# Shorter opening, tile-by-tile projection and the input added by transposes in an attention and feed-forward layer on eight cores

## The edit

- The row for `spread` becomes a 128-partition tile, zero but for its first partition, multiplied by a 128 x 128 tile of ones.
- Dummies before `spread`: 14 become 12; between it and the key projection: 14 become 5; 5 new ones stand behind the key projection.
- The transposes of the keys come ahead of the queries of pair 0; ScalarE, VectorE (`fold_lo(0)`, `q_low(0)`) and GpSimd (`rope_parts(0)`) take the matching order.
- In the last two turns only tile 0 is projected (pair 0, then pairs 1 to 3); tile 0's other pairs and then all of tile 1 follow the loop.
- The input is no longer loaded a second time; it is added by four transposes of its transposed copy, ahead of the last scores.
- From turn 5 on VectorE makes `o_low` ahead of the maxima.

```diff
-PROJECTED = {NP - 2: [0, 1], NP - 1: [2]}
+PROJECTED = {NP - 2: [0], NP - 1: [1, 2, 3]}
...
-        ones = sb("ones", [1, P])
+        ones = sb("ones", [P, P])
+        row = sb("row", [P, ROW])
...
-            sp.dma_start(x_res[:, :, :], x.rearrange("(t p) c -> p t c", p=P)).then_inc(x_loaded, 16)
...
+            def input_residual():
+
+                pe.wait_ge(q_lo_ready, NP)
+                for t in range(NT):
+                    for c in range(NC):
+                        nc.tensor.matmul(out_ps[t][:, c * P:(c + 1) * P], xt[:, c, t * P:(t + 1) * P], ident[:, :],
+                                         start=(c == 0), stop=False, is_transpose=True)
...
-            keep_busy(14, t_ps[0])
-            pe.wait_ge(line_ready, 1)
-            nc.tensor.matmul(spread_ps[:, 0:LINE - AT_NORM], ones[:, :], line[:, AT_NORM:], start=True, stop=True)\
+            keep_busy(12, t_ps[0])
+            pe.wait_ge(row_ready, 1)
+            nc.tensor.matmul(spread_ps[:, 0:ROW], ones[:, :], row[:, :], start=True, stop=True)\
                 .then_inc(spread_done, 1)
-            keep_busy(14, t_ps[0])
+            keep_busy(5, t_ps[0])
             pe.wait_ge(wkva_loaded, 16)
             pe.wait_ge(xt_loaded, 16)
...
             last.then_inc(ckv_done, 1)
+            keep_busy(5, t_ps[0])
             fold_a(0)
             fold_a(1)
-            queries(0)
             pe.wait_ge(c_ready, 1)
             pe.wait_ge(ident_ready, 1)
...
             last.then_inc(kt_done, 1)
+            queries(0)
             queries(1)
...
                 transposes(s)
+                if s == NP - 3:
+                    input_residual()
...
-                if s == NP - 3:
-                    pe.wait_ge(q_lo_ready, NP)
-                    pe.wait_ge(x_loaded, 16)
-                    for t in range(NT):
-                        residual(out_ps, x_res, t)
-                if s in PROJECTED:
-                    project(PROJECTED[s])
+                project(PROJECTED.get(s, []), [0])
                 values(s)
-            for t in range(NT):
-                project(range(3, NP), [t])
+            project(range(4, NP), [0])
+            project(range(NP), [1])
...
             nc.vector.memset(ones[:, :], 1.0)
+            nc.vector.memset(row[:, :], 0.0).then_inc(row_products, 1)
...
+            nc.vector.tensor_copy(row[0:1, 0:LORA], line[:, AT_NORM:LINE])
...
-            fold_lo(0)
             dve.wait_ge(k_swapped, 1)
...
             last.then_inc(c_ready, 1)
+            fold_lo(0)
             fold_lo(1)
-            q_low(0)
...
+            q_low(0)
             q_low(1)
...
                 pt_copy(s)
+                if s >= NP - 3:
+                    o_low(s - 1)
...
-                if s >= 1:
+                if 1 <= s < NP - 3:
                     o_low(s - 1)
...
-            rope_parts(0)
             pool.wait_ge(msq_ready, 1)
             pool.wait_ge(mhalf_ready, 1)
             nc.gpsimd.tensor_tensor(rms[:, :], msq[:, :], mhalf[:, :], ALU.pow).then_inc(rms_ready, 1)
+            rope_parts(0)
```

More of the change, by code:

```diff
@@ L48, with layer @@
 HALF = ROPE // 2
-AT_SIN, AT_NORM, AT_SAME, AT_SWAP, LINE = ROPE, 2 * ROPE, 2 * ROPE + LORA, 3 * ROPE + LORA, 4 * ROPE + LORA
+AT_SIN, AT_NORM, LINE = ROPE, 2 * ROPE, 2 * ROPE + LORA
+ROW_SAME, ROW_SWAP, ROW = LORA, LORA + ROPE, LORA + 2 * ROPE
 WB_O, WB = 2 * LORA, 2 * LORA + 2 * HID
-def layer(nc, x, xt_in, wkva, line_in, wa, wb, wff, out):
+def layer(nc, xt_in, wkva, line_in, wa, wb, wff, out):
     with ExitStack() as ctx:
@@ L68, in layer @@
         mask = sb("mask", [P, 2 * P])
-        ones = sb("ones", [1, P])
+        ones = sb("ones", [P, P])
         line = sb("line", [1, LINE])
+        row = sb("row", [P, ROW])
         cs_sq = sb("cs_sq", [1, 2 * ROPE])
         cs_prod = sb("cs_prod", [1, ROPE])
-        spread = sb("spread", [P, LINE - AT_NORM])
+        spread = sb("spread", [P, ROW])
         k_raw, k_swap = (sb(n, [P, NT, ROPE]) for n in ("k_raw", "k_swap"))
@@ L83, in layer @@
         ff_hi, ff_lo = (sb(f"ff_{n}", [P, NL + ND, WF], F32R) for n in ("hi", "lo"))
-        x_res = sb("x_res", [P, NT, HID])
         xt = sb("xt", [P, NC, S])
@@ L123, in layer @@
         dn_ps = [o_bank, b_ps]
-        line_loaded, xt_loaded, wkva_loaded, x_loaded = (sem(f"{n}_loaded") for n in ("line", "xt", "wkva", "x"))
+        line_loaded, xt_loaded, wkva_loaded = (sem(f"{n}_loaded") for n in ("line", "xt", "wkva"))
         wa_loaded = [sem(f"wa{s}_loaded") for s in range(NP)]
@@ L132, in layer @@
             sem(f"{n}") for n in ("zeroed", "ident_ready", "mask_ready", "mhalf_ready", "warm_ready"))
-        line_products, line_ready, spread_done, spread_ready, k_swapped = (
-            sem(n) for n in ("line_products", "line_ready", "spread_done", "spread_ready", "k_swapped"))
+        row_products, row_ready, spread_done, spread_ready, k_swapped = (
+            sem(n) for n in ("row_products", "row_ready", "spread_done", "spread_ready", "k_swapped"))
         ckv_done, ckv_ready, ssq_ready, msq_ready, rms_ready, c_ready = (
@@ L474, in gate_up_high @@
                 copy(chunk_of(ff_hi, j), raw_of(j)).then_inc(gu_hi_ready, 1)
-            act.dma_start(line[:, 0:AT_SAME], line_in).then_inc(line_loaded, 16)
+            act.dma_start(line[:, :], line_in).then_inc(line_loaded, 16)
             act.wait_ge(xt_loaded, 16)
@@ L488, in _ @@
             fold_hi(1)
-            q_parts(0)
             act.wait_ge(kt_done, 1)
@@ L492, in _ @@
             copy(kt_hi[:, :], kt_ps[:, 0:S]).then_inc(kt_hi_ready, 1)
+            q_parts(0)
             q_parts(1)
@@ L598, in _ @@
             nc.vector.memset(ones[:, :], 1.0)
+            nc.vector.memset(row[:, :], 0.0).then_inc(row_products, 1)
             dve.wait_ge(line_loaded, 16)
-            tt(cs_sq[:, :], line[:, 0:2 * ROPE], line[:, 0:2 * ROPE], ALU.mult).then_inc(line_products, 1)
-            tt(cs_prod[:, :], line[:, 0:ROPE], line[:, AT_SIN:AT_NORM], ALU.mult).then_inc(line_products, 1)
-            dve.wait_ge(line_products, 2)
+            tt(cs_sq[:, :], line[:, 0:2 * ROPE], line[:, 0:2 * ROPE], ALU.mult).then_inc(row_products, 1)
+            tt(cs_prod[:, :], line[:, 0:ROPE], line[:, AT_SIN:AT_NORM], ALU.mult).then_inc(row_products, 1)
+            dve.wait_ge(row_products, 3)
+            nc.vector.tensor_copy(row[0:1, 0:LORA], line[:, AT_NORM:LINE])
             for k in range(2):
                 at, other = k * HALF, ROPE + (1 - k) * HALF
-                tt(line[:, AT_SAME + at:AT_SAME + at + HALF], cs_sq[:, at:at + HALF], cs_sq[:, other:other + HALF], ALU.add)
+                tt(row[0:1, ROW_SAME + at:ROW_SAME + at + HALF], cs_sq[:, at:at + HALF], cs_sq[:, other:other + HALF],
+                   ALU.add)
             for k in range(2):
-                last = tt(line[:, AT_SWAP + k * HALF:AT_SWAP + (k + 1) * HALF], cs_prod[:, HALF:], cs_prod[:, 0:HALF],
+                last = tt(row[0:1, ROW_SWAP + k * HALF:ROW_SWAP + (k + 1) * HALF], cs_prod[:, HALF:], cs_prod[:, 0:HALF],
                           ALU.subtract)
-            last.then_inc(line_ready, 1)
+            last.then_inc(row_ready, 1)
             dve.wait_ge(xt_hi_ready, 1)
@@ L613, in _ @@
             dve.wait_ge(spread_done, 1)
-            nc.vector.tensor_copy(spread[:, :], spread_ps[:, 0:LINE - AT_NORM]).then_inc(spread_ready, 1)
+            nc.vector.tensor_copy(spread[:, :], spread_ps[:, 0:ROW]).then_inc(spread_ready, 1)
             dve.wait_ge(ssq_ready, 1)
@@ L620, in _ @@
             for k in range(2):
-                swap = spread[:, AT_SWAP - AT_NORM:AT_SWAP - AT_NORM + HALF].unsqueeze(1).broadcast_to([P, NT, HALF])
+                swap = spread[:, ROW_SWAP:ROW_SWAP + HALF].unsqueeze(1).broadcast_to([P, NT, HALF])
                 tt(k_swap[:, :, k * HALF:(k + 1) * HALF], k_raw[:, :, (1 - k) * HALF:(2 - k) * HALF], swap, ALU.mult)
-            same = spread[:, AT_SAME - AT_NORM:AT_SWAP - AT_NORM].unsqueeze(1).broadcast_to([P, NT, ROPE])
+            same = spread[:, ROW_SAME:ROW_SWAP].unsqueeze(1).broadcast_to([P, NT, ROPE])
             tt(ckv[:, :, LORA:P], k_raw[:, :, :], same, ALU.mult).then_inc(k_swapped, 1)
-            fold_lo(0)
             dve.wait_ge(k_swapped, 1)
@@ L790 @@
     for b in range(N_CORES):
-        own = {"x": xs[b], "xt": xs[b].reshape(S, NC, P).transpose(2, 1, 0)}
+        own = {"xt": xs[b].reshape(S, NC, P).transpose(2, 1, 0)}
         cores.append({f"{name}_dram": laid(a) for name, a in {**own, **shared}.items()})
```

## The computation

```python
def attention(x, Wq, Wkva, w_norm, Wkvb, Wo, cos, sin):   # x: 256 x 256 per core, 16 heads
    q_nope, q_pe = split(x @ Wq.T, [128, 64])             # per head
    c, k_pe = split(x @ Wkva.T, [64, 64])                 # shared by the heads
    k_nope, v = split(rms_norm(c, w_norm) @ Wkvb.T, [128, 128])
    q_pe, k_pe = (a * cos + rotate_half(a) * sin for a in (q_pe, k_pe))
    scores = concat(q_nope, q_pe) @ concat(k_nope, k_pe).T * 192 ** -0.5
    return softmax(causal(scores)) @ v, all heads together, @ Wo.T

x = layernorm(x + attention(x, ...))
x = layernorm(x + (silu(x @ w_gate.T) * (x @ w_up.T)) @ w_down.T)     # 256 -> 1024 -> 256
```

## Baseline

| | before |
|---|---|
| median of 3 runs | 89.86 us (89.69 to 89.88) |
| the profiled execution | 89.87 us, span 88.1 us on the slowest core (85.9 to 88.1) |
| PE busy (TensorE matmul) | 81.9 us, 93% |
| PEld busy (weight load) | 73.9 us, 84% |
| DVE / ACT / POOL busy | 53.0 / 44.6 / 34.0 us |
| granted TensorE clock | 1.0 on all cores |
| chain that ended last | PE 75%, ACT 8%, DVE 8% |
| read from HBM | 10.09 MB |

### One profiled run, no edit

The page is one execution under the profiler, slowest core; times in us unless marked ns, Lnnn a source line. Parts: engine busy times, 40 slices in busy tenths (PEclk is TensorE's granted clock), DMA queues, the critical chain, the costliest instruction groups (busy, mean ns, idle before and its releaser), DMA issues.

```text
span 88.1 us, 1850 instructions; the slowest of 8 cores (85.9 to 88.1 us)
## 1 busy us (share of the span) xinstructions
PE 81.9 (93%) x638; PEld 73.9 (84%) x638; DVE 53.0 (60%) x188; ACT 44.6 (51%) x147; POOL 34.0 (39%) x70
## 2 busy tenths in 40 slices
PE   4999999999999999999999999999899999999900
PEld 4979999997996989979798856789788999999800
DVE  2340093548475967859677886773651699884550
ACT  4120245484949795968859796361021344651000
POOL 5005089024578365290702415000289990000220
PEclk9999999999999999999999999999999999999999
DMA  1979988999784964019140600150000000000011
GB/s 54 156 288 319 315 222 189 245 295 335 239 224 126 257 180 155 1 37 283 74 148 1 207 32 0 43 195 7 0 0 0 0 0 7 0 4 0 0 60 60
DMA packets 4027, 10.47 MB, mean 119 GB/s; under 512 B 433, under 2 KB 1074, under 8 KB 4018
## 3 DMA queue, kind: packets, MB, share of 16 engines
q1 hardware_dynamic: 4016, 10.36, 41.4%
q10 hardware_dynamic: 2, 0.00, 0.0%
HBM read 10.09 MB, written 0.26 MB: 118 GB/s over the span
## 4 chain that ended last, share of the span: by engine, by line
PE 75%; ACT 8%; DVE 8%; issue 3%; POOL 1%; POOLq 1%
PE t_ps L253 8%; ACT prob L455 6%; PE t_ps L298 5%; PE a_ps L262 5%; PE o_ps L313 5%; PE b_ps L323 4%; PE q_ps L246 3%; PE q_ps L248 3%; PE q_ps L247 3%; PE s_ps L287 3%; PE s_ps L423 2%; PE t_ps L424 2%; PE s_ps L424 2%; PE t_ps L428 2%; PE s_ps L428 2%
## 5 line engine op out<-in xcount | busy, mean ns | idle before, releaser
L713 POOL TENSOR_SCALAR prob<-prob,rrow 128x128 f32<-128x128 f32 (+1 forms) x32 | 13.2, 430 | 20.6 <-DVE rrow L564 20.5
L455 ACT ACTIVATE prob<-prob,nmax 128x128 f32<-128x128 f32 (+1 forms) x32 | 14.2, 443 | 4.9 <-DVE nmax L557 4.9
L726 POOL TENSOR_TENSOR rstd<-vareps,mhalf 128x1 f32<-128x1 f32 x4 | 2.2, 551 | 20.8 <-DVE vareps L590 20.8
L557 DVE CUSTOM_DVE_ANT_0 prob<-s_ps,mask 128x128 f32<-128x128 f32 (+1 forms) x32 | 9.6, 354 | 0.1
L246 PE MATMUL q_ps<-xt_hi,a_hi 128*128 128x256 f32 x28 | 8.0, 287 | 0.1
L247 PE MATMUL q_ps<-xt_lo,a_hi 128*128 128x256 f32 x28 | 7.9, 282 | 0.0
L248 PE MATMUL q_ps<-xt_hi,a_lo 128*128 128x256 f32 x28 | 7.9, 282 | 0.0
L253 PE MATMUL t_ps<-warm 128*128 128x256 f32 x28 | 6.7, 427 | 1.2 <-DVE warm L597 1.2
L253 PEld LDWEIGHTS t_ps<-warm 128*128 128x128 f32 x28 | 6.1, 328 | 1.6 <-DVE warm L597 1.2
L262 PE MATMUL a_ps<-wa_raw 128*128 128x64 f32 x56 | 7.1, 271 | 0.0
L262 PEld LDWEIGHTS a_ps<-wa_raw 128*128 128x128 f32 x56 | 7.1, 196 | 0.0
(11 more groups left out here) (148 smaller groups left out, 241.5 us busy)
## 6 DMA issues: line engine op xcount, KB each, us to landing
wa_raw<-wa_dram SPq DMA_DIRECT2D x8, 448.0 KB, 6.4
ff_raw<-wff_dram SPq DMA_DIRECT2D x6, 512.0 KB, 5.3
wb_raw<-wb_dram SPq DMA_DIRECT2D x8, 320.0 KB, 4.4
xt<-xt_dram SPq DMA_DIRECT2D x1, 256.0 KB, 3.2
x_res<-x_dram SPq DMA_DIRECT2D x1, 256.0 KB, 4.5
out_dram<-y SPq DMA_DIRECT2D x2, 128.0 KB, 1.9
wkvat<-wkva_dram SPq DMA_DIRECT2D x1, 128.0 KB, 2.0
line<-line_dram ACTq DMA_DIRECT2D x1, 0.8 KB
```

The costliest lines, as they stand in the source:

```text
L455: last = nc.scalar.activation(prob[:, i, h, cols], prob[:, i, h, cols], ACT.Exp, bias=nmax[:, i, h, t:t + 1], scale=-1.0, accum_out=rowsum ...
L557: last = nc.vector.tensor_tensor_reduce(out=prob[:, i, h, cols], in0=s_ps[h][:, cols], in1=mask[:, (1 - t) * P:2 * P], scale=-SCALE, scala ...
L713: last = nc.gpsimd.tensor_scalar(prob[:, i, h, cols], prob[:, i, h, cols], rrow[:, i, h, t:t + 1], 1.0, ALU.mult, ALU.mult)
```

## Measured

The edit saved 2.4% of the run time.

The changed kernel takes 0.9762 of the time before, 95% interval 0.9745 to 0.9779: 2.1 us less, 87.6 us from 89.8 (before: median 89.78 us of 4 runs; after: 87.61 and 87.68 us). The forecast was 87.0 us. Two more runs of 89.06 and 89.51 us, in which one core had a lower granted clock, are left out of the ratio, and since the page is of that core (7: granted clock 0.50 from 11 to 14 us, after TensorE had waited 0.81 and 0.97 us for weights), the stages are read from core 4.

A forecast was written before the change was run, and what follows sets the result against it. TensorE hardly rests from the first fold on, so the folds' start and what stands between the last values and the second stage bound the kernel: 89.86 - 2.1 - 0.3 - 0.4 = 87.0 us (87.06 rounded), range 86.2 to 88.2.

The forecast's parts named there:

- terms for the opening: Kernel start, up to the folds: fewer dummies, faster projection, five dummies behind it; folds near 8.3 instead of 10.46 us, -2.1 us.
- gain at the end of attention: Last turns of attention: -0.3 us from adding the input by transposes, -0.4 us from earlier tile 1 statistics.
- 2.6 us from eleven fewer dummies: Ahead of the key projection: 28 dummies become 17, at 0.24 us each, so it can start 2.6 us sooner.
- up to 0.8 us from the pace under the key projection: Key projection, eight passes in 1.71 us: a dense spread product brings the 2.4 GHz level sooner, saving up to 0.8 us.
- 0.6 to 1.2 us back for five dummies behind it: Between key projection and folds: the five new dummies cost 0.6 to 1.2 us of the gain.
- Each dummy removed was priced as time won: Opening: each of the 11 removed dummies counted at its full 0.24 us, 2.6 us in all.
- The faster pace, in the forecast, was worth half of the key projection: Key projection: the 2.4 GHz level coming sooner saves up to 0.8 of its 1.71 us.
- Nothing more was booked for turning the keys ahead of the first queries: Before the first queries: keys turned earlier, but GpSimd's rope parts now follow the norm's root; no further gain.
- The middle passes the gain on: Between opening and end of attention: loads run ahead, so the opening's gain should pass through.
- 0.3 us from four transposes instead of four products: End of attention: the input's four passes at 0.21 us become four transposes at 0.14 us, -0.3 us.
- 0.4 us from tile 1's statistics starting at once: End of attention: tile 0's sum ends nine products sooner, freeing VectorE when tile 1's sum ends, -0.4 us.
- The other side: Opening into queries: fewer dummies delay the faster level, adding 4.5 us against 2.6 + 0.7 won, 91 us; slower 0.04.

The follow-up runs named there:

- The late part alone: Kernel before plus tile 0 projected ahead of tile 1, input added by four transposes without second load, `o_low` ahead of maxima from turn 5: ratio 0.9991, 89.71 us.

## Looking back

### Why the time came out near the forecast, and which steps of the forecast were wrong

The main cause of the gain is that TensorE reaches its faster pace sooner, on every core, because the small product that spreads the norm and rope row no longer has its operands on a single partition. Before, seven of eight cores ran at the slower pace (0.21 us from one 256-column dummy to the next, the 1.2 GHz level) until 8.9 to 10.5 us; the eighth was at the faster one by 5.0 us and had a span of 85.9 us against 87.2 to 88.1. In the changed kernel all eight doubled their pace at 4.0 to 7.1 us. With the product on 128 partitions put alone into the kernel before, all did so at 4.5 to 6.8 us and the kernel took 0.980 of its time, 1.8 us less; the whole change took 2.1 off. With the product on one partition put back into the changed kernel, four cores doubled their pace only at 8.9 to 10.7 us and 1.1 us of the gain went.

The forecast time was near, and in part by luck: its terms for the opening were wrong one by one and made up for each other, and most of its gain at the end of attention did not come.

- *The forecast took 2.6 us from eleven fewer dummies, up to 0.8 us from the pace under the key projection, and gave 0.6 to 1.2 us back for five dummies behind it: 2.1 us in all.* (The terms add up to 2.2 to 2.8.) With the opening changed and the rest as before the kernel took 0.974 of its time, 2.3 us less, so the total was right. The split was not. On the cores that the result compares (6 before, 4 after) the projection starts 2.94 us sooner: 2.35 from the eleven dummies, which are 0.21 us each and not 0.24, and 0.59 around the spread product, for which nothing was booked (the next instruction starts 0.39 us after it and not 0.94). The projection gained 0.21 us and not 0.8, since the pace doubles only at its end there. The five dummies cost 0.67, and 0.37 go to the second fold, which now waits for its weights. That leaves 2.11 us at the second fold.
- *Each dummy removed was priced as time won.* It is won only when the pace doubles early. With eleven fewer dummies in front of the projection, five behind it and the thin product, the pace on the slowest core still doubled at 10.7 us (10.5 before), the first fold went at the slower pace, 1.59 us from its start to that of the next fold instead of 0.94, and the kernel gained 1.1 us. The two gains also overlap, 1.8 us from the dense product alone and 1.1 without it, because the loads of weights stand behind both: the second fold starts at 8.3 to 9.5 us in every kernel with the dense product, and on seven of the eight cores of the changed kernel a fold waits for its weights (on the eighth the first queries wait 0.26 us for GpSimd's low part). The forecast did not ask when the next load lands.
- *The faster pace, in the forecast, was worth half of the key projection.* It was mis-sized. It also halves dummies (the fourteen behind the spread product took 3.36 us before and 1.96 to 2.90 with the dense product), and on the core that sets the time the doubling comes 3.4 us sooner (7.1 instead of 10.5). All of this case's kernels begin at the slower pace, at 1.2 us, and no core was at the faster one before 4.0 us. The Trainium skill, in "TensorE: Matmul & The Clock Gate", section "What's actually happening", says that the throttled state is the default and that activity releases it; the traces agree (0.21 us a dummy at first, 0.12 after the doubling).
- *Nothing more was booked for turning the keys ahead of the first queries.* That was right within 0.1 us. From the second fold to the first scores the slowest core took 5.13 us before (11.19 to 16.32) and core 4 takes 4.94 after (9.08 to 14.02), but core 2 of the kernel before, with the early pace and the old order, took 4.92. No run changed this order alone.
- *The middle passes the gain on.* Right: from the first scores to VectorE's softmax copy of turn 5 it is 33.26 us before and 33.27 after.
- *0.3 us from four transposes instead of four products, 0.4 us from tile 1's statistics starting at once.* This is the step that failed: of the 0.7 us, 0.1 was left. The input took 0.44 us (47.09 to 47.53) instead of 1.06 (51.21 to 52.27), 0.6 less. The statistics began 0.2 us sooner, 0.32 us behind the start of the last product and not 0.52; the forecast had counted to 0.12 behind it, but they wait until it ends. Both were lost again in a new wait. The input now stands ahead of the last scores, so the last exponentials began 0.44 us later against the softmax copy (1.70 us behind it instead of 1.26), and ScalarE copies fold 6 only behind them, while TensorE, with the input out of the way, came to fold 7 sooner: it waited 0.83 us for the low part of fold 6. VectorE's `o_low` ahead of the maxima has a share too: with the input's transposes back behind fold 6 the exponentials were still 0.22 us late, and 0.3 us of the wait stayed. The late part alone measured 0.999 (0.997 to 1.0012), no gain. With ScalarE's copy of fold 6 put between the last exponentials, and VectorE's low part ahead of their reciprocals, the changed kernel took 86.7 us instead of 87.6, ratio 0.966 of the kernel before. The forecast read the products that went away, and not what stood between fold 6 and fold 7 on ScalarE.
- *The other side: fewer dummies leave TensorE at its slower pace into the queries, 91 us.* It did not come about: in every profiled run all cores reached the faster pace before their queries. With the thin product the latest core doubled its pace at 10.7 us, at the start of its second fold and still before its queries, and the kernel took 88.7 us.

The forecast of 87.0 us lay 0.6 us below the 87.6 measured: 0.6 us of the late part did not come, while the opening gave 0.2 more, and the rest is within what the intervals leave. What no run separates is why the thin product puts the pace off: it stands on one partition, and it is also longer than the dense one.

### What to carry to other kernels

- Read the pace of TensorE instruction by instruction at the start, on all cores: a share of 93% busy and a granted clock of 1.0 hid a stretch at half pace of up to 9 us (1.2 to 10.5), and one core that left it early had a span 1.3 to 2.2 us shorter than the rest. Where a small product has to stand among warming dummies, try its operands padded to all partitions, before the number of dummies is cut: with the thin product in place, fewer dummies only brought work forward into the slower pace.
- When work is taken out of the queue of the busiest engine, look at what the next instruction there waits for on the slower engines, and where that copy stands in their order. Here two copies moved gave more (0.9 us) than the whole late part had been forecast to.

### What the runs showed of the hardware that was not expected

- A product of 192 columns with its operands on one partition, among full ones, put off the doubling of TensorE's pace on seven of eight cores (until 8.9 to 10.5 us) in the kernel before, and on four of eight (8.9 to 10.7 us) behind twelve dummies. With 128 partitions, all but one of them zeros, all eight doubled it by 6.8 us in the first kernel and by 7.1 in the second.
- With the thin product no core doubled its pace between 5.0 and 8.8 us: it came during the product, or more than 3 us behind it. In the changed kernel it came anywhere from 4.0 to 7.1 us, with the same instructions, on the cores of one execution.
- At the slower pace the next instruction started 0.94 us after the thin product and 0.39 us after the dense one, though the dense one reads 128 times the operands.
- The slow pace at the start is not in the granted clock that the profile shows: it stands at 1.00 while the dummies start 0.21 us apart.
